# Causal attention stage: the mask in 32x32 tiles of the array, the router in column groups, and a new order of maxima and exponentials

**Profiler page.** How to read it: one execution, slowest core, us unless ns; L and a number is a source line. 1 busy time by engine, 2 the same in 40 slices (tenths; PEclk the granted TensorE clock), 3 DMA queues, 4 the chain that set the end, 5 groups by cost and what they waited for, 6 DMA issues and landing times. The chain is left out here.

```text
span 1486.5 us, 31975 instructions
## 1 busy us (share of the span) xinstructions
PE 1376.9 (93%) x10161; PEld 1075.0 (72%) x10162; DVE 813.7 (55%) x1574; ACT 775.6 (52%) x2986; POOL 613.4 (41%) x736
## 2 busy tenths in 40 slices
PE   6999999999998699999999999972689999999996
PEld 6988898898887577878787878762456666666654
DVE  5555545544555377777777777747333333333332
ACT  6676766767675177777777777751122222222221
POOL 2456644454442132323232323215445555555553
PEclk9999999999998699999999999985799999999998
DMA  7233433243222412121212121219655555555554
GB/s 269 65 128 127 136 118 106 92 133 108 90 99 85 169 43 79 59 82 56 85 56 85 56 85 56 76 45 303 198 94 92 97 88 96 86 97 89 95 86 70
DMA packets 73100, 151.70 MB, mean 102 GB/s; under 512 B 13424, under 2 KB 15088, under 8 KB 72688
## 3 DMA queue, kind: packets, MB, share of 16 engines
q0 software_dynamic: 32256, 79.78, 23.7%
q1 hardware_dynamic: 40816, 71.56, 14.7%
HBM read 81.81 MB, written 69.50 MB: 102 GB/s over the span
## 5 line engine op out<-in xcount | busy, mean ns | idle before, releaser
L663 ACT ACTIVATE b_probs<-b_bank,b_neg_max 128x128 f32<-128x128 f32 x512 | 179.3, 403 | 61.3 <-DVE b_neg_max L764 61.3
L252 ACT ACTIVATE a_probs<-a_bank,a_neg_max 128x64 f32<-128x64 f32 x512 | 152.7, 406 | 77.3 <-DVE a_neg_max L334 77.3
L1336 PE MATMUL d_bank<-halves,d_xg_T_hi 128*128 x576 | 188.4, 409 | 2.3 <-DVE d_xg_T_lo L1260 2.3
L1160 POOL DMA_INDIRECT out<-d_y,d_idx_out x72 | 116.0, 1611 | 148.2 <-DMA out<-d_y,d_idx_out 110.6
L590 POOL TENSOR_TENSOR b_rstd<-b_var,b_minus_half 128x1 f32<-128x1 f32 x64 | 35.1, 548 | 326.6 <-DVE b_var L723 323.9
L386 PE MATMUL a_bank<-a_x_hi,wqkv_hi 128*128 128x256 f32 x512 | 145.7, 285 | 12.4 <-DVE wqkv_lo L293 9.9
L1352 PE MATMUL d_bank<-weights_arena,d_hidden_T 128*128 x288 | 143.3, 620 | 10.5 <-issue 8.6
L386 PE MATMUL a_bank<-a_x_hi,wqkv_lo 128*128 128x256 f32 x512 | 145.4, 284 | 0.0
L386 PE MATMUL a_bank<-a_x_lo,wqkv_hi 128*128 128x256 f32 x512 | 145.4, 284 | 0.0
L252 ACT ACTIVATION_READ_ACCUMULATOR a_probs<-a_bank,a_neg_max 128x1 f32 x512 | 138.4, 300 | 0.0
L245 ACT ACTIVATE a_k_blk<-a_bank,a_bqk_sb 32x256 f32<-32x256 f32 x256 | 119.3, 466 | 33.2 <-PE a_bank L386 30.0
(11 more groups left out here) (198 smaller groups left out, 3522.4 us busy)
## 6 DMA issues: line engine op xcount, KB each, us to landing
halves<-halves_dram POOLq DMA_DIRECT2D x16, 1024.0 KB, 13.9
a_x_raw<-x_pairs SPq DMA_DIRECT2D x16, 512.0 KB, 4.1
weights_arena<-w POOLq DMA_DIRECT2D x32, 256.0 KB, 3.3
h_dram<-h_out SPq DMA_DIRECT2D x32, 256.0 KB, 2.0
h1b_dram<-a_h1b SPq DMA_DIRECT2D x32, 256.0 KB, 4.2
halves_dram<-chunk_hi POOLq DMA_DIRECT2D x32, 256.0 KB, 2.3
halves_dram<-chunk_lo POOLq DMA_DIRECT2D x32, 256.0 KB, 2.9
next_h<-h_dram SPq DMA_DIRECT2D x32, 256.0 KB, 2.8
```

Of the source, the lines that this page charges most:

```text
L252: last = nc.scalar.activation(probs[a][:, h, :], bank[2 * a + i][:, (h % 8) * SEG:(h % 8 + 1) * SEG], ACT.Exp, bias=neg_max[a][:, h:h + 1] ...
L663: last = nc.scalar.activation(probs[:, g, j, :], bank[g][:, j * P:(j + 1) * P], ACT.Exp, bias=neg_max[:, h:h + 1], accum_out=sums[:, h:h + 1])
L1160: pool.indirect_dma_start(out_dram, bass.IndirectOffsetOnAxis(idx_out[par][:, 0:1], 0), y[par][:], None, compute_op=ALU.add).then_inc(adde ...
L1336: last = nc.tensor.matmul(bank[2 + par][:], x[:, kt], w, start=n == 0, stop=n == 3 * KT - 1)
```

**Starting point.**

- time, median of 3 (lowest to highest): 1483.35 us (1482.72 to 1488.88)
- the profiled execution: 1488.04 us
- its span: 1486.5 us
- TensorE busy in the span: 1376.9 us (93%)
- VectorE busy: 813.7 us (55%)
- ScalarE busy: 775.6 us (52%)
- GpSimd busy: 613.4 us (41%)
- mean granted TensorE clock: 0.962

**Reference program.**

```python
q = (x @ Wq + bq)...; k, v = (x @ Wkv + bkv)...      # 16 query heads, 4 key/value heads, 32 wide
q = apply_rope(q, pos); k = apply_rope(k, pos)
causal = k_pos[None, :] <= q_pos[:, None]
scores = einsum('bhqd,bhkd->bhqk', q, k) * scale
scores = where(causal, scores, -inf)
attn = softmax(scores, axis=-1)
y = einsum('bhqk,bhkd->bhqd', attn, v)
h = h + (y @ Wo + bo)
...
logits = layernorm(h) @ router_w.T                    # 8 experts
topk_vals, topk_idx = top_k(logits, 2)
```

**Patch.** The mask is laid out as four blocks of 32 query rows, repeated for each group of 32 partitions, and goes into the scores' banks as sixteen products of a 32x32 identity with a 32x128 block that is read four times over (512 columns). The router's weights are padded from 8 to 32 columns; each of its four pieces of the contraction goes to its own column group, so that four partial sums come to stand on four groups of partitions, transposed. VectorE copies them to SBUF (ahead of the rotary sum), and a product with a 0/1 matrix adds them up and turns them back; ScalarE, not VectorE, now copies the logits. The maxima go ahead of y's low half and of the second normalisation, and the exponentials of the last group of heads move into the next iteration of ScalarE, behind the copy of the transposed second normalisation and ahead of the copy of v.

```diff
-        mask_16 = sb("mask_16", [P, NG, P], BF16)
+        mask_16 = sb("mask_16", [P, 4, P], BF16)
...
+        parts = sb("parts", [P, P])
...
         def _(act):
             nc.scalar.copy(ident_16[:], ident[:])
-            for g in range(NG):
-                last = nc.scalar.copy(mask_16[:, g, :], mask_f[:])
-            last.then_inc(consts_16, 1)
+            nc.scalar.copy(mask_16[:], mask_f[:]).then_inc(consts_16, 1)
...
+            def take_logits(t):
+                act.wait_ge(logits_full, t + 1)
+                nc.scalar.copy(logits[:, bass.ds(t * NE, NE)], bank[6][:, P:P + NE]).then_inc(logits_taken, 1)
...
             def iteration(i, new, mid, routed, next_norm):
-                if new:
-                    take_v(i)
                 if routed:
                     take_xn2_T(i - 3)
                 if mid:
+                    exps(i - 1, (3,))
+                if new:
+                    take_v(i)
+                if mid:
                     take_probs_T(i - 1)
                     take_recip_T(i - 1)
                 if new:
                     take_qT_kT(i)
                 if next_norm:
                     xT_high(i + 1)
+                if routed:
+                    take_logits(i - 3)
                 if mid:
                     y_high(i - 1)
                 if new:
-                    exps(i)
+                    exps(i, (0, 1, 2))
...
-            def take_logits(t):
-                dve.wait_ge(logits_full, t + 1)
-                nc.vector.tensor_copy(logits[:, bass.ds(t * NE, NE)], bank[5][:, PAIR:PAIR + NE]).then_inc(logits_taken, 1)
+            def take_parts(t):
+                dve.wait_ge(parts_full, t + 1)
+                nc.vector.tensor_copy(parts[:], bank[5][:, PAIR:PAIR + P]).then_inc(parts_taken, 1)
...
                 if next_norm:
                     norm_h1(i + 1)
+                if routed:
+                    take_parts(i - 3)
                 if new:
                     rope(i)
                 if late:
                     residual_sum(i - 2)
                     stats_of_h2(i - 2)
-                if routed:
-                    take_logits(i - 3)
                 if mid:
                     scale_y(i - 1)
                 if next_norm:
                     xT_low(i + 1)
+                if new:
+                    maxima(i)
                 if mid:
                     y_low(i - 1)
                 if late:
                     norm_h2(i - 2)
-                if new:
-                    maxima(i)
...
-            def scores(t):
+            def mask(t):
                 if not known(t) or t > 0:
                     pe.wait_ge(pT_taken, 4 * t)
-                for g in range(NG):
-                    nc.tensor.matmul(bank[g][:], ident_16[:], mask_16[:].rearrange("p g k -> p (g k)"), start=True, stop=False)
+                    pe.sem_inc(pe_held, 1)
+                for c in range(4):
+                    for g in range(NG):
+                        r, q = slice(HD * g, HD * g + HD), slice(HD * c, HD * c + HD)
+                        nc.tensor.matmul(bank[g][q, :], ident_16[r, r], mask_16[r, c].unsqueeze(1).to_broadcast([HD, 4, P]), start=True, stop=False)
+
+            def scores(t):
                 pe.wait_ge(qT_taken, t + 1)
                 pe.wait_ge(kT_taken, t + 1)
...
                 else:
                     pe.wait_ge(y_done, min(t + 2, NTILE))
+                    pe.wait_ge(parts_taken, t)
+                for kt in range(KT):
+                    last = nc.tensor.matmul(bank[5][kt * HD:(kt + 1) * HD, PAIR:PAIR + P], router_sb[:, kt], xn2_T[:, kt], start=True, stop=True)
+                last.then_inc(parts_full, 1)
+
+            def add_parts(t, new):
+                pe.wait_ge(parts_taken, t + 1)
+                if new:
+                    pe.wait_ge(kT_taken, t + 4)
+                else:
+                    pe.wait_ge(h2_done, min(t + 2, NTILE))
                     pe.wait_ge(logits_taken, t)
-                for kt in range(KT):
-                    last = nc.tensor.matmul(bank[5][:, PAIR:PAIR + NE], xn2_T[:, kt], router_sb[:, kt], start=kt == 0, stop=kt == KT - 1)
-                last.then_inc(logits_full, 1)
+                nc.tensor.matmul(bank[6][:, P:P + NE], parts[:], part_sum[:], start=True, stop=True).then_inc(logits_full, 1)
...
                 if next_norm:
                     transpose_x(i + 1)
+                if new:
+                    mask(i)
+                if routed:
+                    add_parts(i - 3, new)
                 if new:
                     scores(i)
...
-        "mask": f(np.where(p[None, :] <= p[:, None], 0.0, -1e30)),
+        "mask": f(np.tile(np.where(p[None, :] <= p[:, None], 0.0, -1e30).reshape(4, HD, P).transpose(1, 0, 2), (4, 1, 1))),
+        "part_sum": f(np.eye(HD)[p % HD][:, :NE]),
```

More of the change, by code:

```diff
@@ L489, in causal_attention @@
         wo_hi, wo_lo = sb("wo_hi", [P, KT, D], F32R), sb("wo_lo", [P, KT, D], F32R)
-        ident, mask_f, cos_sb, sin_sb, bq_sb, bk_sb, bv_sb, router_sb = (small[n] for n in ("ident", "mask", "cos", "sin", "bq", "bk", "bv_col", "router"))
+        ident, mask_f, cos_sb, sin_sb, bq_sb, bk_sb, bv_sb, router_sb, part_sum = (small[n] for n in ("ident", "mask", "cos", "sin", "bq", "bk", "bv_col", "router", "part_sum"))
         ident_16 = sb("ident_16", [P, P], BF16)
-        mask_16 = sb("mask_16", [P, NG, P], BF16)
+        mask_16 = sb("mask_16", [P, 4, P], BF16)
         minus_half = sb("minus_half", [P, 1])
@@ L529, in causal_attention @@
         xn2_T_full, xn2_T_taken = sem("xn2_T_full"), sem("xn2_T_taken")
+        parts_full, parts_taken = sem("parts_full"), sem("parts_taken")
         logits_full, logits_taken = sem("logits_full"), sem("logits_taken")
-        dve_held, pool_held = sem("dve_held"), sem("pool_held")
+        dve_held, pool_held, pe_held = sem("dve_held"), sem("pool_held"), sem("pe_held")
         known = lambda t: isinstance(t, int)
@@ L656, in take_qT_kT, with exps @@
                 nc.scalar.copy(kT[:], bank[6][:, 0:P]).then_inc(kT_taken, 1)
-            def exps(t):
-                for g in range(NG):
+            def take_logits(t):
+                act.wait_ge(logits_full, t + 1)
+                nc.scalar.copy(logits[:, bass.ds(t * NE, NE)], bank[6][:, P:P + NE]).then_inc(logits_taken, 1)
+            def exps(t, groups):
+                for g in groups:
                     act.wait_ge(max_done, 4 * t + g + 1)
@@ L684, in iteration @@
             def iteration(i, new, mid, routed, next_norm):
+                if routed:
+                    take_xn2_T(i - 3)
+                if mid:
+                    exps(i - 1, (3,))
                 if new:
                     take_v(i)
-                if routed:
-                    take_xn2_T(i - 3)
                 if mid:
@@ L919, in weigh_values @@
                 if not known(t) or t > 1:
-                    pe.wait_ge(logits_taken, t - 1)
+                    pe.wait_ge(parts_taken, t - 1)
                 else:
@@ L930, in project_out @@
                 pe.wait_ge(y_lo_done, t + 1)
+                if not known(t) or t > 1:
+                    pe.wait_ge(logits_taken, t - 1)
                 if known(t) and t == NTILE - 1:
@@ L1400, in shape_constants @@
     }
-SMALL = {"ident": [P, P], "mask": [P, P], "cos": [P, HD], "sin": [P, HD], "bq": [P, D], "bk": [P, P], "bv_col": [P, 1], "bo": [P, D], "router": [P, KT, NE]}
+SMALL = {"ident": [P, P], "mask": [P, 4, P], "part_sum": [P, NE], "cos": [P, HD], "sin": [P, HD], "bq": [P, D], "bk": [P, P], "bv_col": [P, 1], "bo": [P, D], "router": [P, KT, HD]}
 TABLES = {"before": [P, P], "expert_m8": [P, NE], "expert_low": [P, NE, NE], "rows_full": [P, NTILE], "part_1": [P, 1], "part_pad": [P, 1],
@@ L1485, in laid_out @@
         "bo": repeated(L0_attn_bo),
-        "router": by_rows(L0_ffn_router_w.T),
+        "router": by_rows(np.pad(np.asarray(L0_ffn_router_w).T, ((0, 0), (0, HD - NE)))),
         "w12": c(w12.reshape(NTILE, P, D)),
```

**Forecast.** TensorE was taken to bound the causal stage; 0.96 + 0.92 - 0.55 - 0.30 - 0.22 = 0.81 us a tile, 26 us over 32 tiles, about 25 showing, gave 1458 us, range 1446 to 1473.

**Effect.** New time over old: 0.9872, so faster.

| | |
|---|---|
| time, median (lowest to highest) | 1466.88 us (1465.99 to 1468.49) |
| beside it, the kernel before | 1483.66 us (1482.72 to 1488.88) |
| ratio, with its 95% interval | 0.9872 (0.9855 to 0.9889) |
| profiled execution, its span | 1465.99 us, 1464.4 us |
| TensorE busy in the span | 1353.8 us (92%) |

The account below looks back on a forecast made before the run.

Parts of the forecast that it names:

- TensorE as the bound: Causal stage: TensorE busy for all of 100 us at full clock, its work following without a gap in each 14.93 us iteration.
- The mask: Mask ahead of the scores: sixteen 32x32 tile products at about 0.55 us replace four full products at 0.96 us.
- The forecast's way to a slower kernel: Mask tiles of different column groups do not overlap: 3.8 us instead of 0.96, time about 1560 us; slower given 0.07.
- The router: Router on TensorE: four column groups at 0.30 us replace about 0.92 us; the product summing their parts adds about 0.22 us.
- The order: Maxima ahead of y's low half, exponentials earlier: removes no work; second normalisation ends 3.9 us behind scores, before its transpose at 4.3.
- The sum: Mask and router savings less their replacements on TensorE: 0.81 us a tile, 26 us over 32 tiles, about 25 showing.

**Why the prediction was right in kind and too large in size.**

The main cause is that an iteration of the causal stage fell from 14.93 to 14.25 us (mean of some 22 tiles). Of these 0.68 us, 0.49 us are TensorE's shorter time on the mask and 0.20 us a wait of the old router for its input that is gone; 0.02 us came from the column groups, and 0.03 us were lost in the projections of x. The new order on the other engines and an earlier copy of the router's result were what let this show. From the scores of tile 1 to those of tile 31 the stage took 446.2 us before and 425.8 us after, 20.4 us less, against 1483.66 - 1466.88 = 16.8 us between the medians, and 16.5 to 21.5 us by the interval of the ratio.

These shares are read from TensorE's groups and depend on each other. With the mask's four full products put back alone, the changed kernel took 1473.5 us and an iteration 14.55 us, so that the tiles are worth 0.30 us a tile beside the column groups; beside the old router TensorE's groups make them worth 0.49 us, since there is then no sum of partial logits, which takes 0.2 us more behind tiles than behind full products. The mask's tiles alone in the kernel before were not run.

**TensorE as the bound: right of the changed kernel, not quite of the kernel before.** The forecast took TensorE's work to follow without a gap, as its row was busy for 100 of 100 us at a granted clock of 1.00 in both traces. But in the kernel before the router was held for 0.20 us of each tile, and the wait closed a loop: transposes of x, ScalarE's copy of them, VectorE's queue up to the maxima (3.06 us), sixteen exponentials and the copy of the router's input (7.10 us), then the router and what follows it up to the next transposes of x (4.77 us), which is the whole 14.93 us. The mask was not on that loop, and TensorE's own work was 0.20 us shorter than it. In the changed kernel no such wait is left, and there TensorE does set the pace.

**The mask: right, and a little better than forecast.** The forecast was 0.55 us for sixteen products, taken from the scores' 34 ns a record, and so a gain of 0.41 us. They took 0.365 us, not much more than one full product of the old mask (0.96 / 4 = 0.24 us). The transposes of x ahead of them, behind which the array's shape now changes, went from 0.492 to 0.590 us, which leaves 0.49 us. The Trainium skill (TensorEngine Tiling (Array Packing), Tiling Modes) says that tiles run independently and that a change of the tiling mode drains the engine. The trace agrees with the first, with 0.365 us for sixteen tiles, and fits the second, with 0.10 us more ahead of a change, though no record shows the drain itself. The forecast's way to a slower kernel, that tiles of different column groups do not overlap (1560 us), fell with these 0.365 us.

**The router: the step that failed.** The forecast took all 0.92 us of the old router for work of TensorE and gave 0.40 us of it to the column groups. Of the 3.90 us of output projection and router before, 0.20 us was waiting for ScalarE's copy of the router's input, which ended at 717.92, with the router's first weight load at 717.97. With the old router, and only its logits copied ahead of the rotary sum, in the otherwise changed kernel, the kernel took 1463.7 us and an iteration 14.27 us, so that the column groups saved 0.02 us a tile, which is nothing that the times can tell: the ratio to the kernel before is 0.9844 without them and 0.9872 with them, and the intervals overlap. Their own 0.36 us came with 0.32 us for the sum, not the 0.22 that was forecast, and 0.09 us more at the end of the output projection (2.980 for 2.886 us), where the array now changes its shape.

**The order: the forecast said that it removes no work and that TensorE would go on setting the pace; it left out that the order was a condition of the gain.** The forecast held that y's low half and the second normalisation would still end ahead of the transpose that needs them; they did, 3.7 us behind the scores and 0.6 us ahead of it. But put back alone in the changed kernel, the old order made it 1479.2 us, 12 us slower, with the same products: the router waited 0.5 us a tile more for the copy behind sixteen exponentials. The loop told above set the pace there with 14.77 us, and the scores were over 1.06 us before the maxima began, so that the mask's saving could not show. The slack that the forecast counted, 24 us in 100 of VectorE and 28 of ScalarE, was no slack on that chain.

**The place of the copy ahead of the rotary sum: not in the forecast at all.** The new order takes k half a microsecond later (5.46 for 4.95 us behind the start of the projections), GpSimd's half of the rotation follows, and with it the rotary sum and all that stands behind it on VectorE. A copy of the router's result in its old place then holds TensorE's weighing of the values: 0.62 us a tile, and 1500.4 us in all, in the kernel before with only the new order; 0.97 us a tile, and 1490.8 us, in the changed kernel with only this copy moved back. In the changed kernel, then, the old order costs 12 us, the old place of the copy 24 us, and only both new ones together leave TensorE without a wait that the kernel before did not have (its weight loads for the values wait 0.17 us a tile for the transposed probabilities, before as after); this is why the parts do not add.

**The sum: 0.81 us a tile forecast, 0.68 measured, over 30 iterations rather than 32.** That the two are so near is in part luck: of the 0.40 us forecast for the column groups 0.02 us came, while the mask gave 0.08 us more than forecast and the wait that went, 0.20 us, stood in no term. What is left between 20.4 us in the causal stage and 16.8 us between the medians was not traced to a cause: four runs of the kernel before spread over 6 us, and the spans of the two profiled executions differ by 22.1 us. The causal stage's first transpose came between 497.8 and 502.0 us in the eight traces, and 502.0 us was the changed kernel's.

**What to carry to other kernels.**

TensorE can be waiting though its row shows no idle time: look whether the row of its weight loads names a releaser, and compare the group's time with the same group in a kernel where the input is early. Where such a wait comes back in every iteration, follow the loop that it closes: only work on that loop shortens the iteration, as the mask's did not in the old order. When a stage is bound by one engine, list for each of its groups which copy must come ahead and how long before it that copy ends; a reordering that frees one copy delays another, so move it together with the copies that share its queue, and price the parts by undoing each alone. Products in smaller tiles paid here where many of one shape stand together, as the sixteen of the mask do; a single group of four column tiles between full products gave its gain back to the product that adds up its parts and to longer groups beside it.

**What was not expected of the hardware.**

Sixteen 32x32 products of 512 columns took 0.365 us, about 1.5 times one full product of the same columns at 0.24 us. A group of TensorE took 0.09 to 0.10 us longer where the group behind it has another array shape: 0.492 to 0.590 us for the four transposes ahead of the mask's tiles, and 2.886 to 2.980 us for the output projection ahead of the router's column groups. A third case fits: with the mask in four full products, transposes of x and mask took 1.45 us ahead of the scores (32 rows deep), and 1.35 us (719.82 - 718.47) ahead of the sum of the partial logits, which has the full shape. That the change of shape is the reason is read from these places; no run varied it alone.
